# Where 32 weighting multiplies of VectorE stand between the scan and the output projection

## What was changed

The loop with the 32 multiplies is moved behind the `u_bf` additions, the `C` matmuls and the output projection. The projection has no VectorE instruction, so in VectorE's own order the multiplies now stand behind the four `u_bf` additions and ahead of the first `acc` addition of expert 0's down stage. The instructions themselves, their number and their operands are the same. The waits of the down matmuls are on the count of the last multiply of their token slice, as before.

```diff
                 pump_all()
                 sc_chain = cnt["s_sc"]
-                for stt in range(NST):
-                    for fc in range(NFC):
-                        fwl = [("s_sc", bc0_done)] if (stt == 0 and fc == 0) else []
-                        ew_done[(0, fc, stt)] = ve(
-                            lambda e, fc=fc, stt=stt:
-                            e.tensor_mul(act_w[:, fc, stt * STW:(stt + 1) * STW],
-                                         act_w[:, fc, stt * STW:(stt + 1) * STW],
-                                         wbc[:, 0, stt * STW:(stt + 1) * STW]),
-                            wait=fwl)
-                wbc_cons0 = cnt["s_ve"]
 
                 if PH < 3: raise _Done()
                 vstate = {}
...
                 sc_attn = cnt["s_sc"]
+                for stt in range(NST):
+                    for fc in range(NFC):
+                        fwl = [("s_sc", bc0_done)] if (stt == 0 and fc == 0) else []
+                        ew_done[(0, fc, stt)] = ve(
+                            lambda e, fc=fc, stt=stt:
+                            e.tensor_mul(act_w[:, fc, stt * STW:(stt + 1) * STW],
+                                         act_w[:, fc, stt * STW:(stt + 1) * STW],
+                                         wbc[:, 0, stt * STW:(stt + 1) * STW]),
+                            wait=fwl)
+                wbc_cons0 = cnt["s_ve"]
```

## The computation

```python
xn = layernorm(x)
# recurrent branch
u, sp = xn @ Wi.T + bi, xn @ Ws.T + bs
state = tanh(state @ A.T + u_t @ B.T) + sp_t        # for each token t
attn = (states @ C.T) @ Wo.T + bo
# mixture of 8 experts, top 2 weights w[token, expert]
gate = minimum(gu_gate, 7); up = clip(gu_up, -7, 7)
act = (up + 1) * gate * sigmoid(1.702 * gate)       # for each expert
ffn = sum over e of w[:, e] * (act_e @ down_e + bias_e)
out = x + attn + ffn
```

## Where the time went without the edit

| what | before |
|---|---|
| time, median of 2 runs | 1718.12 us (1718.08 to 1718.16) |
| the profiled execution, its own time | 1717.97 us |
| its span, first to last instruction, slowest core | 1716.4 us (cores 1710.1 to 1716.4) |
| TensorE matmuls busy | 1493.3 us (87%) |
| VectorE busy | 900.1 us (52%) |
| ScalarE busy | 571.0 us (33%) |
| GpSimd busy | 120.3 us (7%) |
| mean granted TensorE clock of a core | 0.928 to 0.931 |
| chain that ended last, by engine | TensorE 81%, VectorE 6%, DMA 5%, ScalarE 4%, issue 4% |

### One profiled run, no edit

One profiled execution on the slowest core, in us unless ns is written; L12 is line 12 of the kernel. 1 busy time (PEld: TensorE's weight loads), 2 busy tenths in 40 slices (PEclk: granted clock), 3 DMA queues, 4 the chain that ended last, 5 costly groups with the idle time before them and its releaser, 6 DMA issues.

```text
span 1716.4 us, 26049 instructions; the slowest of 8 cores (1710.1 to 1716.4 us)
## 1 busy us (share of the span) xinstructions
PE 1493.3 (87%) x6998; PEld 672.0 (39%) x6998; DVE 900.1 (52%) x2131; ACT 571.0 (33%) x1045; POOL 120.3 (7%) x230
## 2 busy tenths in 40 slices
PE   1451499849999999999999999999999999999984
PEld 0220244412444444444444444444444444444442
DVE  4433366650456645663565356536653665366534
ACT  3432233434045305530553055305530553055300
POOL 2000000000000000000000000000000000000011
PEclk9765699966999999999999999999999999999995
DMA  5400012200222221222222222221232123212148
GB/s 136 106 31 1 1 26 32 32 13 7 38 31 38 44 37 32 38 44 38 31 38 44 38 31 38 44 40 29 40 47 39 25 40 48 37 26 42 22 82 237
DMA packets 36315, 74.67 MB, mean 44 GB/s; under 512 B 4864, under 2 KB 4864, under 8 KB 36176
## 3 DMA queue, kind: packets, MB, share of 16 engines
q0 software_dynamic: 31424, 55.71, 21.7%
q1 hardware_dynamic: 4752, 17.30, 2.9%
HBM read 120.10 MB, written 8.39 MB: 75 GB/s over the span
## 4 chain that ended last, share of the span: by engine, by line
PE 81%; DVE 6%; DMA 5%; ACT 4%; issue 4%; DVEq 1%; ACTq 0%; POOL 0%; POOLq 0%; SPq 0%
PE pb L284 26%; PE pb L865 26%; PE pb L274 24%; DMA xres<-xm 2%; DVE etu L310 1%; PE pb L745 1%; ACT et L323 1%; PE pb L750 1%; PE pb L478 1%; DVE act_w L710 1%; PE pb L490 1%; DVE acc L881 1%; DVE etg L315 1%; PE pb L692 1%; DVEq L175 1%
## 5 line engine op out<-in xcount | busy, mean ns | idle before, releaser
L274 PE MATMUL pb<-xn_fm,wgu 128*128 128x512 bf16 x2048 | 497.9, 384 | 0.7
L284 PE MATMUL pb<-xn_fm,wgu 128*128 128x512 bf16 x2048 | 490.0, 379 | 0.0
L865 PE MATMUL pb<-act_w,wdb_ 128*128 128x512 bf16 x2048 | 451.6, 383 | 6.9 <-DVE acc L881 6.0
L881 DVE TENSOR_TENSOR acc<-acc,pb 128x512 bf16<-128x512 bf16 x256 | 176.1, 688 | 294.3 <-PE pb L865 292.4
L865 PEld LDWEIGHTS pb<-act_w,wdb_ 128*128 128x128 bf16 x2048 | 201.3, 99 | 254.1 <-issue 18.4
L274 PEld LDWEIGHTS pb<-xn_fm,wgu 128*128 128x128 bf16 x2048 | 198.1, 99 | 240.4 <-issue 18.9
L284 PEld LDWEIGHTS pb<-xn_fm,wgu 128*128 128x128 bf16 x2048 | 197.3, 98 | 230.1 <-issue 3.6
L304 ACT CAST etu<-pb 128x512 bf16<-128x512 f32 x224 | 131.3, 586 | 255.3 <-PE pb L284 255.3
L323 ACT ACTIVATE et<-etg 128x512 bf16<-128x512 bf16 x256 | 161.2, 630 | 64.7 <-DVE etg L315 30.9
L302 ACT CAST etg<-pb 128x512 bf16<-128x512 f32 x224 | 131.3, 586 | 93.3 <-PE pb L274 92.6
L838 ACT CAST wbc<-pb 128x512 bf16<-128x512 f32 x28 | 16.4, 586 | 396.0 <-PE pb L832 393.8
(11 more groups left out here) (105 smaller groups left out, 558.5 us busy)
## 6 DMA issues: line engine op xcount, KB each, us to landing
wgu<-Wg POOLq DMA_DIRECT2D x64, 256.0 KB, 4.2
wgu<-Wu POOLq DMA_DIRECT2D x64, 256.0 KB, 3.5
wdb_<-Wd POOLq DMA_DIRECT2D x64, 256.0 KB, 3.5
xln<-xm SPq DMA_DIRECT2D x16, 512.0 KB, 3.5
y<-otm SPq DMA_DIRECT2D x16, 512.0 KB, 5.2
xres<-xm POOLq DMA_DIRECT2D x16, 256.0 KB, 6.1
xln<-xw SPq DMA_DIRECT2D x1, 512.0 KB, 5.6
sWiT<-WiT POOLq DMA_DIRECT2D x1, 256.0 KB, 4.8
```

Source lines behind the costliest of these rows:

```text
L274: e.matmul(bg_[:, 0:STW], wgu[:, 2 * par, dc, :], rhs, start=(dc == 0), stop=(dc == NDC - 1)),
L284: e.matmul(bu2[:, 0:STW], wgu[:, 2 * par + 1, dc, :], rhs, start=(dc == 0), stop=(dc == NDC - 1)),
L865: e.matmul(bk[:, 0:STW], wdb_[:, par, ic, :], act_w[:, ic, stt * STW:(stt + 1) * STW], start=(ic == 0), stop=(ic == NDC - 1), skip_group_c ...
L881: e.tensor_add(acc[:, fc, stt * STW:(stt + 1) * STW], acc[:, fc, stt * STW:(stt + 1) * STW], bk[:, 0:STW]),
```

## Measured

The kernel now needs 0.9% less time.

With the multiplies moved the kernel takes 1702.18 us (median of 9 runs) against 1718.28 us before (8 runs), 16.1 us less. The ratio is 0.991, its 95% interval 0.9897 to 0.9923, which is 13.2 to 17.7 us. Now and then an execution is several per cent slower on half of the chip, whatever the kernel: these two medians hold one such execution of after and two of before, while the ratios and all times of the experiments leave them out.

What follows compares the result with a forecast made beforehand. VectorE's order was taken to set the pace around the change, its 32 multiplies delaying the u_bf additions and TensorE. Starting the additions 15.1 us earlier gave 1718.1 - 15.1 = 1703.0 us; predicted 1703 us, range 1695 to 1708.

Steps and rivals of the forecast that it cites:

- 15.1 us off the path, a time of 1703.0: End of scan: u_bf additions start at about 359.95 instead of 375.05 us; 1718.1 - 15.1 = 1703.0 us, 0.9% faster.
- The multiplies are hidden, with some 20 us to spare, to end at about 379: Under the output projection: 17.2 us of multiplies follow the additions, hidden even if they took twice as long.
- The strongest way to lose the gain: First down matmuls: equal wait returns through multiplies slowed more than twofold, or later weight loads set the pace; about 1718 us.
- The projection keeps its length at a clock of 0.50 (1.2 GHz): Output projection, about 365 to 399 us: TensorE busy 33.71 of 34 us; low clock already present in last sparse scan steps.
- "If instead the clock stayed at 2.4 GHz": Output projection: ScalarE's evictions, 22.0 us busy plus gaps, bound it at about 24; another 10 us saved, near 1692.
- A rival that the runs refute: Filler experiment's rival, wait before the C matmuls: keeping TensorE busy gives back the move's gain; both filled kernels equally fast.

## Afterwards

### Why the prediction was right

**The main cause: VectorE's queue held back four additions that the critical path needed, behind 32 multiplies that nobody needed yet.** In the kernel before, the four additions that form the input of the `C` matmuls started 15.63 us after the last tanh of the scan, and TensorE waited 16.40 us for them. With the multiplies placed behind them, they start 0.55 us after it, and TensorE waits 1.32 us. That is 15.1 us a core, and the same within 0.1 us on all eight. The kernel became 16.1 us faster by the medians, 13.2 to 17.7 by the interval. With 16 of the 32 multiplies left in front the additions came 7.16 us after the tanh, 8.5 us earlier than before, and the kernel took 1710.87 us where the kernel before took 1722.46 us beside it: 11.4 us less by the ratio, interval 7.8 to 15.2.

The Trainium skill, page "PSUM — Partial Sum Buffer", section "Engine vs sequencer instructions", says that the queues of ScalarE, VectorE and GpSimdE are strict FIFO. By that rule the place in the queue decides; the trace agrees, since the additions begin 0.17 us after the last multiply when it is ahead of them.

Point by point:

- **15.1 us off the path, a time of 1703.0.** Right: the predicted interval from tanh to additions was 0.53 us, the measured one 0.55, and the time is 1702.18. The remaining 1 us lies inside the interval. Between the first down matmul of expert 0 and the last of expert 7 the moved kernel's cores took 1283.2 us on average and those of before 1285.2, in one profiled execution each. With the multiplies in front and TensorE kept busy by fillers it was 1283.5 us, so the place of the multiplies alone does not make these 2 us; their cause stays open.
- **The multiplies are hidden, with some 20 us to spare, to end at about 379.** Right: they end at 379.8, and the first down matmul starts at 400.4, 40.15 us after the last tanh. With 32 further multiplies in the same place it started again 40.15 us after the last tanh, and with none at all 40.14 us after it.
- **The strongest way to lose the gain: multiplies slowed down by ScalarE's evictions, with an equal wait at the down matmuls, or the weight loads of the later experts setting the pace.** Neither came. A multiply took 425 ns and an eviction 687 ns, alone or together. The stretch of the down matmuls just named, which holds the weight loads of the later experts, did not grow when it began 15.1 us earlier (1283.2 us against 1285.2).
- **The projection keeps its length at a clock of 0.50 (1.2 GHz).** Right in fact: its 32 pairs, each a matmul with Wo over 128 rows and one with the down bias over 8 rows, took 33.3 us before and after. The reason given, that the clock had fallen in the sparse last steps of the scan, carried little of it, and so far the step was lucky. The clock does fall there: on core 1 of the kernel before it was 0.98 from 358 to 359 us and 0.50 from 359 to 360, about where the last tanh starts. But with fillers that held it at 1.00 up to the projection it fell again a few us into it, and the projection was only some 1.5 us shorter. With the 8-row matmuls replaced by matmuls of 128 rows, and the sparse steps left as they were, the clock rose to 1.00 inside the projection, which then took 27.0 us, 6.3 us less.
- **"If instead the clock stayed at 2.4 GHz": about 24 us for the projection, another 10 us saved, a time near 1692.** This branch did not come, and it was sized too large. In the kernel with full rows an eviction came every 0.83 us at full clock, though it lasts 0.69 us; 31 such steps make 25.9 us (an estimate), and with the first 5 us or so at 0.50 it was the 27.0 us measured. The first down matmul came 6.7 us earlier after the last tanh, and the kernel took 1694.2 us in one execution, 26.1 us less than the kernel before measured beside it.
- **A rival that the runs refute: that idleness and a lost clock were the price of the wait.** With the multiplies in front and 72 filler matmuls in the wait, TensorE was busy and its clock 1.00, the additions still started 15.57 us after the last tanh, and the kernel took 1719.4 us, 0.1% less than the kernel before.

The page "TensorE: Matmul & The Clock Gate" of the Trainium skill, Part 1, says that activity releases the clock's throttle. The down stage agrees: it starts at 400.4 us in the moved kernel at a clock of 0.50, and the clock is 0.50 from 403 to 406 and 0.96 from 406 to 409. The projection does not fit it if activity means busy time: TensorE was busy 33.71 of 34 us there in the kernel before, in pairs of one 128-row and one 8-row matmul, at a clock of 0.50 to the end. The measurement decides: being busy did not raise the clock with half of the matmuls at 8 rows.

### What to carry to other kernels

Look in the timeline for an engine that goes from work that nobody waits for straight to the instruction that ends another engine's long wait: each engine executes in the order of the program, so the urgent instruction belongs in front, and the other work behind the next stage in which that engine idles. Price it by the interval from the moment when the inputs are ready to the start of the urgent instruction, and check that the moved work ends before its own reader starts. A low granted clock in a busy stage is a question of its own: try what the matmuls of that stage are made of, and not only what precedes them: here the first gave 6.3 us of the projection and the second 1.5 us.

### What the runs showed of the hardware that was not expected

- The projection's pairs, a matmul of 8 rows after each of 128, left the clock at 0.50 through 34 us of a busy TensorE, and let it fall from 1.00 when it came in high. With the 8-row matmuls replaced by matmuls of 128 rows it rose, and stayed at 1.00 although TensorE idled a quarter to a third of the time. Whether the rows or the contents of the 8-row matmuls do it was not separated.
- At 0.50 the alternating matmuls also came slower: 33.71 us for 63, 0.54 us each, where the first twelve of the down stage took 5.28 us, 0.44 us each. In the kernel with full rows, at the same clock, the first matmuls of the projection start 0.38 to 0.43 us apart (361.90, 362.28, 362.71, 363.14). There the weights of the next matmul are loaded as the one before it starts (at 361.91 for the matmul of 362.28); for an 8-row matmul they are loaded only just before its own start (365.58 for 365.59, the one before having started at 365.07).
- The end of the scan differs by 8 us between the cores of one execution (last tanh at 351.4 to 359.4 us before, 352.4 to 360.3 after). Core 1 of before and core 5 of after, the slowest of their executions, are those whose scan ended last. A difference between two executions is therefore better read between events of one core than from the spans.
